# A hybrid block's fast-weight layer with its inputs made chunk by chunk inside the chunk loop

### What does this kernel compute?

```python
qkv = hidden_states @ qkv_w.T
q, k, v = jnp.split(qkv, 3, axis=-1)
q = rms_norm(q, q_norm_w); k = rms_norm(k, k_norm_w)
q = l2_normalize(to_heads(q)); k = l2_normalize(to_heads(k)); v = to_heads(v)
lr = jax.nn.softplus(hidden_states @ lr_proj_w.T + lr_proj_b + BASE_LR_INV)
...
def newton_schulz5(G):
    X = X / (jnp.linalg.norm(X, axis=(1, 2), keepdims=True) + 1e-07)
    for a, b, c in NS_COEFFS:
        A = X @ jnp.swapaxes(X, 1, 2)
        Bm = b * A + c * (A @ A)
        X = a * X + Bm @ X
...
def step(carry, xs):
    ...
    dw0, dw1, dw2 = (newton_schulz5(dw0), newton_schulz5(dw1), newton_schulz5(dw2))
    W0 = renorm(W0 + dw0, n0)
    ...
    return ((W0, W1, W2), o)
```

### What does the change do?

The first stage and both scratch tensors are gone. The second stage makes the inputs of chunk 0 itself, ahead of its loop. During the five Newton steps of chunk c (`it` 0 to 4) it makes the inputs of chunk c+1 and keeps them in on-chip memory: the projection in step 0, sums of squares in 0 and 1, head factors in 2, learning rates in 3, transposes in 2 and 4. The input work uses two spare banks of PSUM (6 and 7, which the queries use too); projected rows, squares and transposed rows share memory with tiles of the gradient work. Normalising rows and squaring the projection are now ScalarE's, scaling by the norm weights and by the head factors are GpSimd's; before, normalising and both scalings were VectorE's. For the last chunk only q is made. The chunk loop is unrolled on every engine, and waits are on constants.

```diff
-def fast_weight_inputs(nc, x_in, tok_out, t_out, w_in, lr_bias, norm_w, consts):
...
-def fast_weight_stage(nc, x_in, x_out, tok_in, t_in, w_start, consts, expert):
...
+def fast_weight_stage(nc, x_in, x_out, w_in, lr_bias, norm_w, w_start, consts, expert):
...
+            def scale_heads(c):
+                pool.wait_ge(raw_done, (c + 1) * CT)
+                pool.wait_ge(weights_in, 6 * 16)
+                nc.gpsimd.tensor_tensor(raw[:, :, 0:2 * D], raw[:, :, 0:2 * D], nw[:].unsqueeze(1).broadcast_to([P, CT, 2 * D]), ALU.mult).then_inc(qk_scaled, 1)
+                pool.wait_ge(raw_sums, c + 1)
...
+                pool.drain()
+                nc.gpsimd.tensor_tensor(rms[:], mse[:], negh[:], ALU.pow).then_inc(rms_done, 1)
+            def normalize_heads(c):
+                pool.wait_ge(factor_done, c + 1)
+                pool.wait_ge(qk_squares, c + 1)
+                heads = raw[:, :, 0:2 * D].rearrange("p a (k d) -> p a k d", d=FW_D)
+                nc.gpsimd.tensor_tensor(heads, heads, factor[:].rearrange("p (a k) h -> p a (k h)", k=2).unsqueeze(3).broadcast_to([P, CT, 2 * FW_HEADS, FW_D]),
+                                        ALU.mult).then_inc(heads_done, 1)
...
+            def rated(c):
+                pool.wait_ge(lr_done, c + 1)
...
+                pool.drain()
+                for first, n, i in ((2 * D, 2, 1), (D, 0, 0), (D, 1, 2)):
+                    rate = lr[:].rearrange("p a (h i) -> p a h i", i=3)[:, :, :, i].unsqueeze(3).broadcast_to([P, CT, FW_HEADS, FW_D])
+                    last = nc.gpsimd.tensor_tensor(tok[:, :, n * D:(n + 1) * D].rearrange("p a (h d) -> p a h d", d=FW_D),
+                                                   raw[:, :, first:first + D].rearrange("p a (h d) -> p a h d", d=FW_D), rate, ALU.mult)
+                last.then_inc(tok_done, 1)
...
+            def normalize(c):
+                act.wait_ge(rstd_done, c + 1)
...
+                for a in range(CT):
+                    last = nc.scalar.activation(xn[:, a], xb[:, a], ACT.Identity, bias=shift[:, a:a + 1], scale=rstd[:, a:a + 1])
+                last.then_inc(xn_done, 1)
+            def copy_xt(c):
+                for n in range(2):
+                    act.wait_ge(xt_psum, 2 * c + n + 1)
+                    nc.scalar.activation(xT[:, 512 * n:512 * n + 512], banks[:, SPARE + n], ACT.Copy).then_inc(xt_done, 1)
+            def copy_projections(c):
+                for a in range(CT):
+                    act.wait_ge(w_psum, c * CT + a + 1)
+                    nc.scalar.activation(raw[:, a], banks[:, SPARE + a % 2, 0:W], ACT.Copy)
+                    nc.scalar.activation(squares[:, a], banks[:, SPARE + a % 2, 0:2 * D], ACT.Square).then_inc(raw_done, 1)
+            def square_heads(c):
+                act.wait_ge(qk_scaled, c + 1)
+                act.wait_ge(raw_sums, c + 1)
+                nc.scalar.activation(squares, raw[:, :, 0:2 * D], ACT.Square).then_inc(qk_squares, 1)
...
+            def copy_turned(c, k, first):
+                for n in range(2):
+                    act.wait_ge(t_psum, first + n + 1)
+                    out = Tq[c % 2][:, 2 * n:2 * n + 2] if k == 0 else Tkv[:, 2 * n:2 * n + 2, k - 1]
+                    nc.scalar.activation(out, banks[:, SPARE + n].rearrange("p (b n) -> p b n", b=2), ACT.Copy).then_inc(t_done, 1)
...
+            normalize(0)
+            copy_xt(0)
+            copy_projections(0)
+            act.wait_ge(setup, SETUP)
+            square_heads(0)
+            exponential(0)
+            roots(0)
+            logarithm(0)
+            copy_turned(0, 2, 0)
+            copy_turned(0, 1, 2)
+            copy_turned(0, 0, 4)
+            normalize(1)
+            for c in range(LAST):
                 distribute(c)
                 for b in range(BATCH):
                     s = b % 2
@@ -521,8 +340,9 @@
                         act.wait_ge(back_pool, c * BATCH + b - 1)
...
@@ -533,21 +353,57 @@
...
+                    if it == 0:
+                        copy_projections(c + 1)
                     if it in QUERY_AT:
                         query_tanh(c, QUERY_AT[it])
+                    if it == 1:
+                        square_heads(c + 1)
+                        if c + 1 < LAST:
+                            exponential(c + 1)
+                    if it == 2:
+                        if c + 1 < LAST:
+                            copy_turned(c + 1, 2, turns(c))
+                        roots(c + 1)
+                        if c + 1 < LAST:
+                            logarithm(c + 1)
+                    if it == 4:
+                        if c + 1 < LAST:
+                            copy_turned(c + 1, 1, turns(c) + 2)
+                        copy_turned(c + 1, 0, turns(c) + (4 if c + 1 < LAST else 0))
                 query_tanh(c, BATCH - 1)
-            distribute(CHUNKS - 1)
+                if c + 2 <= LAST:
+                    normalize(c + 2)
+            distribute(LAST)
             for b in range(BATCH):
-                query_tanh(CHUNKS - 1, b)
...
+            def turn_rows(c):
+                pe.wait_ge(xn_done, c + 1)
+                for n in range(2):
+                    for a in range(4):
+                        last = nc.tensor.transpose(banks[:, SPARE + n, a * P:a * P + P], xn[:, 4 * n + a], ident[:])
+                    last.then_inc(xt_psum, 1)
+            def project(c, tiles):
+                for a in tiles:
+                    if a >= 2:
+                        pe.wait_ge(raw_done, c * CT + a - 1)
+                    nc.tensor.matmul(banks[:, SPARE + a % 2, 0:W], xT[:, a * P:(a + 1) * P], w[:], start=True, stop=True).then_inc(w_psum, 1)
+            def turn(c, k):
+                for n in range(2):
+                    for a in range(4):
+                        first = (0, D, 2 * D)[k]
...
+                        last = nc.tensor.transpose(banks[:, SPARE + n, a * P:a * P + P], raw[:, 4 * n + a, first:first + D], ident[:])
+                    last.then_inc(t_psum, 1)
...
-                turn_state(c)
+            pe.wait_ge(weights_in, 6 * 16)
+            turn_rows(0)
+            pe.wait_ge(xt_done, 2)
+            project(0, range(CT))
+            pe.wait_ge(setup, SETUP)
+            pe.wait_ge(raw_done, CT)
+            turn(0, 2)
+            turn_state(0)
+            pe.wait_ge(heads_done, 1)
+            pe.wait_ge(t_done, 2)
+            turn(0, 1)
+            pe.wait_ge(t_done, 4)
+            turn(0, 0)
...
+                turn_rows(c + 1)
+                pe.wait_ge(rs_done, c + 1)
...
                 query(c, 0)
                 output(c, 0)
...
+                    if it == 0:
+                        pe.wait_ge(o_done, c * BATCH + 1)
+                        project(c + 1, range(4))
+                    if it == 1:
+                        pe.wait_ge(raw_done, (c + 2) * CT)
+                    if it == 2 and c + 1 < LAST:
+                        pe.wait_ge(o_done, c * BATCH + 2)
+                        turn(c + 1, 2)
+                    if it == 3 and c + 1 < LAST:
+                        pe.wait_ge(t_done, turns(c) + 2)
                     if it in QUERY_AT:
                         query(c, QUERY_AT[it])
+                    if it == 4:
+                        pe.wait_ge(o_done, c * BATCH + 3)
+                        pe.wait_ge(heads_done, c + 2)
+                        if c + 1 < LAST:
+                            turn(c + 1, 1)
+                            pe.wait_ge(t_done, turns(c) + 4)
+                        turn(c + 1, 0)
                     for g in range(3):
...
+                    if it == 0:
+                        project(c + 1, range(4, CT))
...
+                    if it == 0:
+                        sums_of_rows(c + 1)
+                    if it == 1:
+                        sums_of_heads(c + 1)
+                        if c + 2 <= LAST:
+                            statistics(c + 2, range(4))
+                    if it == 2:
+                        if c + 1 < LAST:
+                            one_and_u(c + 1)
+                        factors(c + 1)
+                    if it == 3:
+                        if c + 1 < LAST:
+                            rates(c + 1)
+                        if c + 2 <= LAST:
+                            statistics(c + 2, range(4, CT))
...
-            fast_weight_inputs(nc, x, tok, turned, fast_qkv, fast_lr_bias, fast_norm, consts)
-            fast_weight_stage(nc, x, x1, tok, turned, fast_start, consts, weights)
+            fast_weight_stage(nc, x, x1, fast_qkv, fast_lr_bias, fast_norm, fast_start, consts, weights)
```

More of the change, by code:

```diff
@@ L88, in fast_weight_inputs @@
-        t_psum, t_done = sem("t_psum"), sem("t_done")
-        SETUP = 1
-        block = ctx.enter_context(nc.Block())
[L92 to L104, removed]
+        xb = sb("xb", [P, CT, D])
@@ new lines, in fast_weight_stage @@
+        stats = sb("stats", [P, CT, 6])
+        mv = sb("mv", [P, CT, 2])
+        vareps = sb("vareps", [P, CT])
```

(233 more changed lines are left out.)

678 lines of the change are left out of this document (185 added, 493 removed).

### What did one profiled run look like?

How to read it: one execution, slowest core, us unless ns; L and a number is a source line. 1 busy time by engine, 2 the same in 40 slices (tenths; PEclk the granted TensorE clock), 3 DMA queues, 4 the chain that set the end, 5 groups by cost and what they waited for, 6 DMA issues and landing times. The chain is left out here.

```text
span 1850.4 us, 26960 instructions
## 1 busy us (share of the span) xinstructions
PE 1232.3 (67%) x9406; PEld 837.2 (45%) x9406; DVE 954.8 (52%) x2142; ACT 659.6 (36%) x1085; POOL 535.2 (29%) x593
## 2 busy tenths in 40 slices
PE   4616968779531392703799998998999984139370
PEld 2414947658331392702244444444444433129370
DVE  5864565556253041415776665776667715304141
ACT  4632222212100151301166654765666660015130
POOL 2424030030436506164024003302400003650616
PEclk9656988889555596855799998999999995559695
DMA  1349011110122232131000010001001002123213
GB/s 43 148 176 406 5 34 57 34 57 0 34 71 66 64 109 67 54 88 40 12 23 3 13 41 8 7 7 48 7 7 30 7 1 67 57 74 101 74 55 89
DMA packets 111650, 105.50 MB, mean 57 GB/s; under 512 B 9264, under 2 KB 95664, under 8 KB 110640
## 3 DMA queue, kind: packets, MB, share of 16 engines
q1 hardware_dynamic: 100224, 85.63, 14.4%
q0 software_dynamic: 8192, 16.79, 3.2%
q10 hardware_dynamic: 3120, 1.57, 0.3%
HBM read 49.17 MB, written 50.59 MB: 54 GB/s over the span
## 5 line engine op out<-in xcount | busy, mean ns | idle before, releaser
L1815 DVE TENSOR_REDUCE att_mx<-att_ps 128x1 f32<-128x512 f32 (+3 forms) x608 | 383.0, 659 | 160.0 <-PE att_ps L1705 115.6
L1583 ACT ACTIVATE att_prob<-att_ps 128x1024 f32<-128x1024 f32 (+3 forms) x384 | 297.6, 810 | 206.4 <-PE att_ps L1717 145.4
L1702 PE MATMUL att_ps<-att_kT,att_q1T 128*128 128x512 bf16 (+3 forms) x768 | 238.9, 341 | 33.3 <-DVE att_mx L1815 11.8
L968 POOL DMA_INDIRECT moe_fetched<-results,moe_fetch_i x128 | 129.4, 1011 | 245.7 <-DMA results<-moe_ys 207.9
L1234 DVE TENSOR_TENSOR moe_hid<-moe_gated,moe_ps_u 128x256 f32<-128x256 f32 (+1 forms) x128 | 62.1, 485 | 260.5 <-ACT moe_gated L1012 169.5
L1714 PE MATMUL att_ps<-att_q2T,att_kT 128*128 128x512 bf16 (+3 forms) x768 | 193.5, 328 | 1.8 <-ACT att_prob L1583 1.2
L1728 PE MATMUL att_pso<-att_prob,att_v 128*32 128x512 f32 (+3 forms) x1536 | 164.9, 502 | 0.0
L1702 PEld LDWEIGHTS att_ps<-att_kT,att_q1T 128*128 128x128 bf16 x768 | 74.4, 98 | 199.3 <-DVE att_mx L1815 143.8
L961 POOL DMA_INDIRECT slots<-moe_rows,moe_place_i x128 | 123.2, 963 | 78.5 <-DVE moe_place_i L1197 41.3
L1079 PE MATMUL moe_ps_g<-moe_xT_hi,expert_wg_hi 128*128 128x256 f32 (+1 forms) x128 | 49.2, 385 | 124.4 <-issue 74.2
L1478 POOL CAST att_qm_rows<-att_nm 128x32 bf16<-128x32 f32 x48 | 15.6, 325 | 371.7 <-DVE att_nm L1824 367.5
(11 more groups left out here) (274 smaller groups left out, 2503.4 us busy)
## 6 DMA issues: line engine op xcount, KB each, us to landing
slots<-fw_zeros SPq DMA_DIRECT2D x2, 5120.0 KB, 28.2
moe_xs<-slots SPq DMA_DIRECT2D x32, 320.0 KB
tok<-prep_tok SPq DMA_DIRECT2D x4, 1536.0 KB, 5.4
turned<-prep_tT SPq DMA_DIRECT2D x4, 1536.0 KB, 8.7
fw_tok<-tok SPq DMA_DIRECT2D x4, 1536.0 KB, 10.4
results<-moe_ys SPq DMA_DIRECT2D x32, 192.0 KB, 2.0
fw_Tkv<-turned SPq DMA_DIRECT2D x4, 1024.0 KB, 6.8
moe_xb<-x SPq DMA_DIRECT2D x8, 512.0 KB, 5.2
```

Of the source, the lines that this page charges most:

```text
L968: pool.indirect_dma_start(fetched[k][:, b * tiles + j], None, results[k], bass.IndirectOffsetOnAxis(ap=fetch_i[b][:, j, k:k + 1], axis=0)) ...
L1583: nc.scalar.activation(prob[(2 * n + pair) % 4][:, :, 0:size], ps2[pair][:, :, 0:size], ACT.Exp, scale=SCORE_SCALE).then_inc(exp_done, 1)
L1702: last = nc.tensor.matmul(out, q1T[t % 2][:, j * P:(j + 1) * P], kT[t][h + k][:, 512 * c:512 * c + size], start=True, stop=not diagonal)
L1815: nc.vector.reduce_max(mx[:, c, j, h:h + g], ps1[unit % 2][:, 0:g * size].rearrange("p (g n) -> p g n", g=g), AX.X).then_inc(max_done, 1)
```

### How long did it take before?

| What | Value |
|---|---|
| Median of 3 runs | 1852.36 us (1851.42 to 1852.57) |
| Profiled execution: its own time | 1852.19 us |
| Span of its trace | 1850.4 us |
| Busy: TensorE (PE) matmul | 1232.3 us (67%) |
| Busy: VectorE (DVE) | 954.8 us (52%) |
| Busy: ScalarE (ACT) | 659.6 us (36%) |
| Busy: GpSimd (POOL) | 535.2 us (29%) |
| Mean granted TensorE clock | 0.802 of full speed |

### What was expected?

It took the kernel's first quarter as a chain, input stage then loop, with TensorE nearly the limit in the loop (85.57 of 107 us). Sum: 1852 - 86 + 35 = 1801 us, 8 times in 10 between 1778 and 1824 us.

### What happened to the run time?

Change in run time: -3.3%.

The changed kernel takes 1789.26 us (median of 4 runs, 1787.81 to 1798.68) against 1852.46 us before (4 runs, 1851.42 to 1853.17): a ratio of 0.967, 95% interval 0.9637 to 0.9703, 63.2 us less. Its profiled execution took 1787.81 us with a span of 1786.0 us, 64.4 us under the span of before.

The account below looks back on a forecast made before the run.

Parts of the forecast that it names:

- the saving ahead of the loop: Ahead of chunk 0: only one chunk's inputs remain, first backward product at about 58 us instead of 143.94, saving 86 us.
- the projection in the first Newton step: Step 0 of a chunk: two banks make projection and copy alternate, about 4 us late at the end.
- the other costs inside the steps: Per chunk: transposes about 3 us, factors and activation-table changes 3 us, VectorE held up by GpSimd 3 us.
- projecting and copying eight tiles: Ahead of the loop, inputs of one chunk: about 8 x (0.68 + 0.50) = 9 us.
- seven GpSimd passes: Ahead of the loop, on the path to ScalarE's first weight copies: passes like the 1.95 us row, 14 us.
- The growth inside the steps: Newton steps that take the next chunk's inputs: 13 us on each of the first two chunks, 9 on the third, 35 together.
- Head factors and activation tables: Inside the Newton steps: factors and activation-table changes add 3 us a chunk.
- The transposes of k and q in step 4: Step 4: they stand ahead of the squared products, with ScalarE's copies between, about 3 us.
- GpSimd holding up VectorE: Inside the Newton steps: GpSimd's longer work delays VectorE, where 0.26 us had taken 2.00 us; another 3 us.
- The scratch traffic was not what the loop waited for: Chunk loop: no time was credited for dropping the scratch traffic.
- Unrolling counted as nothing: Chunk loop on every engine: unrolling it was counted as no gain or loss.
- Later stages: Behind the chunk loop: they keep their length, no change in time.

### Why was the prediction right on the main term, and which terms were mis-sized?

The prediction was 1801 us, as 86 us saved ahead of the loop and 35 us given back inside it. The time is 1789.26 us, within the predicted range of 1778 to 1824 us. The mechanism was right. Three terms were mis-sized (the saving ahead of the loop, the projection in the first Newton step, and the other costs inside the steps), and one statement was wrong. That the sum came out 12 us off is luck in part: a saving put too high and a projection put too low stood against other costs put too high and a gain in the last chunk that was not counted.

**The main cause.** Only one chunk's inputs stand ahead of the loop now; those of the other three chunks are made inside Newton steps, where they cost much less than they take. With the same operations put between the chunks instead, on chip and unrolled all the same, the kernel took 1872.83 us in its one run, 83.6 us more than with them inside the steps and 18.4 us more than the kernel before beside it. So neither the merged stages nor the skipped scratch tensors carry the gain by themselves: with the inputs in the open, the three chunks are 37.8, 40.6 and 23.8 us longer than in the kernel before, and with the inputs inside the steps 7.9, 7.2 and 7.2 us. A block between the chunks whose pieces overlap better was not run, so the 83.6 us hold against this block.

**The saving ahead of the loop** was put at 86 us, with the first backward product at an estimated 58 us. It ran at 63.27 us, 80.7 us earlier than the 143.94 us of before. The two pieces with a price of their own came out: projecting and copying eight tiles took 9.3 us (17.82 to 27.08 us) where 9 us were put, seven GpSimd passes 14.0 us where 14 us were put. For the first that is luck. The 0.68 us taken for a tile's projection is the mean of one of two entries that the trace of the kernel before has for each product: 64 entries, busy for 33.2 us, for 32 tiles, so 1.04 us a tile; and projection and copying partly overlap. The missing 5 us are in the rest, estimated as one lump of 35 us and measured as 40.0 us. One part of it is shown. Beside GpSimd's scaling of q and k a VectorE operation of 0.26 us took 4.40 us, and ahead of the loop the path waits for it: with GpSimd made to wait until that operation was through, the stretch from the bias sums to the first backward product took 34.44 us instead of 36.16 us. How the other 3.3 us are made up is open. The end of that path is in ScalarE's timeline of the changed kernel (columns: start, duration, operation, count, idle before and its releaser):

```profile
56.34 3.18 ACT L268 ACTIVATE fw_xn<-fw_xb,fw_shift,fw_rstd 128x128 f32<-128x128 f32 x8 [4.26 <-POOL fw_shift L190]
59.43 1.67 ACT L309 ACTIVATE fw_wb<-fw_state 32x256 f32<-32x256 f32 x4
61.12 1.53 ACT L312 ACTIVATE fw_wb<-fw_banks 32x256 f32<-32x256 f32 x4
62.66 0.56 ACT L314 ACTIVATE fw_w1b<-fw_banks 64x128 f32<-64x128 f32 x2
```

Chunk 0's q is copied by 52.09 us, but ScalarE works in order and normalises chunk 1 first. For that it waits until GpSimd has multiplied chunk 0 by its rates and then made chunk 1's row scales and shifts, the releaser in the first line; only then come the weight copies. The prediction had this normalising in its lump, without a figure of its own.

**The growth inside the steps** was put at 13, 13 and 9 us, 35 us together. The chunks grew by 22.3 us: 26.5 us inside the steps (10.27, 9.75 and 6.52 us), less 4.2 us by which the rest of the chunks became shorter, which the prediction did not have and no run explains. Newton step 0, which takes the projection, was put at 4 us, with projection and copying taking turns; it grew by 8.4 us, 8.2 us and, for the last chunk, 6.4 us. About 2 us of the first two figures are VectorE's stall beside GpSimd, of which the next paragraph tells. The two PSUM banks that projection and copying share hardly mattered: TensorE waited 0.4 us for copies and spent 6.2 us on the projections themselves, nearly all of it on the path. The price of step 0 is TensorE's own work. What was too dear is the rest. Head factors and activation tables were put at 3 us. Step 2, where they stand, grew by 1.65 and 1.30 us in the first two chunks, but TensorE also transposes v there (1.04 us) and VectorE works at the learning rates. In the third, which has the factors and the table load for their roots but neither v nor learning rates, it did not grow (10.23 us before and after), so the factors cost nothing there. The transposes of k and q in step 4 were put at 3 us and cost 2.05 us.

**GpSimd holding up VectorE** was put at 3 us a chunk. The stall came, a 0.26 us operation took 4.42 us in step 0, but in the loop it costs nearly nothing: step 1 shrank from 13.53 to 11.78 us, since the products it waits for were ready. With GpSimd made to wait until that operation was through, step 0 fell by 2.1 us, step 1 rose by 1.7 us, and the kernel took 1790.64 us. The step of the reasoning that failed is that delays were added up one by one, although here the late engine found its next inputs ready. Ahead of the loop, where nothing gave the time back, the same stall did cost 1.7 us.

**"The scratch traffic was not what the loop waited for"** was wrong for the last chunk. Its first output came 14.47 us after its weight copies and now comes 9.49 us after them: in the kernel before, SyncE asked for the last chunk's q only when the store of the chunk before had landed. With that load moved ahead of the store, into a second tile for q, in the unrolled kernel before, this stretch took 9.65 us instead of 14.50 us. The end-to-end times of those two kernels, 1855.66 and 1857.77 us with runs spread over 9 and 8 us, can't show 5 us clearly; the stretch can. With the rest of the last chunk it is 5.5 us of the gain.

**Unrolling counted as nothing** holds: the kernel before with its loop unrolled had a ratio of 1.0017, interval 1.0003 to 1.0032. Later stages did keep their length, 1333.3 and 1333.0 us.

In sum, in the spans of the two profiled executions: -80.9 us to the first gradient operation, +22.3 us in three chunks, -5.5 us in the last chunk, -0.3 us behind it, -64.4 us.

### What carries over to other kernels?

A preparatory stage that a serial loop waits for is worth hiding piece by piece in the loop's own gaps, but the gain is the hiding, not the merging: the same pieces in one block between the iterations lengthened three chunks by 102.2 us, more than the 80.7 us saved ahead of the loop. Price each piece on the engine that is nearly full there: TensorE's 6.2 us of projections cost 6.4 us in the last chunk, while VectorE's extra work, 17.8 us in the first chunk, cost about 2 us at most (0.4 us over steps 0 and 1 and up to 1.65 us in step 2), since most of it stood in waits. And look for loads that an engine asks for only after it has waited for a store to land: here the trace booked the wait for such a load as "issue".

### What did the runs show of the hardware?

VectorE and GpSimd hold each other up by whole operations, and it depends on the operands. Beside GpSimd's 4.59 us pass over q and k a VectorE operation with two operands in SBUF, the on-chip memory, took 4.42 us instead of 0.26 us. The other way round, a GpSimd product of 128x8 that began at 165.28 us, just behind such a VectorE operation (165.19 to 165.87 us), took 0.66 us, where the same product took 0.21 us at 56.10 us. Beside GpSimd's next pass (145.87 us, 3.64 us long), VectorE's timeline in the changed kernel reads:

```profile
145.71 1.88 DVE L674 TENSOR_TENSOR fw_thirds<-fw_banks,fw_block_ones 128x512 f32<-128x512 f32 x3
147.68 2.38 DVE L679 SCALAR_TENSOR_TENSOR fw_thirds<-fw_thirds,fw_eyes 128x512 f32<-128x512 f32 x1
```

Three operations with one operand in PSUM, the memory that TensorE writes, keep their pace (1.88 us for three, 1.87 us elsewhere), while the next, with both operands in SBUF, takes 2.38 us instead of 0.69 us and ends 0.55 us after the pass. The Trainium skill says so in "SBUF — State Buffer", section "Who interferes with whom": a VectorE instruction with two SBUF inputs contends with a GpSimd instruction that reads SBUF, and the later one is blocked, not slowed. The trace agrees, with 4.42 us beside 4.59 us.

TensorE's clock fell in the midst of busy steps. In the run with GpSimd's scaling behind the bias sums the granted clock was 1.00 from 146.0 to 150.8 us and 0.55 from 150.8 to 159.0 us, close to the lower level of 1.2 GHz, with TensorE busy for 3.65 of the 4.80 us before and for all 8.20 us after. The Newton step in which it fell took 17.59 us, where the same step of the next chunk took 13.49 us. The changed kernel's profiled run has 1.00 in that step (153.0 to 158.0 us). The 4.1 us are of one execution, and no cause was found for them.
